# Attention scores as three passes over split queries and keys, in a two-layer graph kernel

**Trace summary.** The page is one execution under the profiler, slowest core; times in us unless marked ns, Lnnn a source line. Parts: engine busy times, 40 slices in busy tenths (PEclk is TensorE's granted clock), DMA queues, the critical chain, the costliest instruction groups (busy, mean ns, idle before and its releaser), DMA issues.

```text
span 3098.5 us, 78637 instructions
## 1 busy us (share of the span) xinstructions
PE 3011.6 (97%) x26980; PEld 2705.9 (87%) x26980; DVE 2245.4 (72%) x4975; ACT 2427.6 (78%) x6218; POOL 1885.4 (61%) x1747
## 2 busy tenths in 40 slices
PE   6899999999999999999999999999999999999996
PEld 5788988988988988988888888888888889889885
DVE  5677777777777777777777777777777777777763
ACT  3688888788788778878878878878878888887874
POOL 3356666666666666665665665665665665666664
PEclk9999999999999999999999999999999999999998
DMA  3000010010010010100100100100100100100100
GB/s 145 25 29 27 24 34 27 24 34 27 24 34 20 30 30 20 34 30 21 34 27 24 34 27 24 34 27 24 34 27 24 34 27 24 34 27 24 34 12 15
DMA packets 101943, 93.54 MB, mean 30 GB/s; under 512 B 14736, under 2 KB 101008, under 8 KB 101776
## 3 DMA queue, kind: packets, MB, share of 16 engines
q1 hardware_dynamic: 101904, 93.00, 9.6%
HBM read 76.17 MB, written 16.78 MB: 30 GB/s over the span
## 4 chain that ended last, share of the span: by engine, by line
PE 86%; DVE 6%; issue 3%; ACT 3%; POOL 1%; DVEq 0%; DMA 0%; POOLq 0%; SPq 0%; ACTq 0%
PE ps_f L291 11%; PE ps_f L293 10%; PE ps_f L292 10%; PE ps_ao L497 8%; PE ps L291 5%; PE ps L292 5%; PE ps L293 5%; PE ps L477 4%; PE ps L487 4%; PE ps_ao L544 4%; PE ps_g L293 3%; PE ps_g L292 3%; PE ps_g L291 3%; ACT norm L701 2%; PE ps_ao L291 2%
## 5 line engine op out<-in xcount | busy, mean ns | idle before, releaser
L1046 POOL TENSOR_TENSOR hid_lo<-hid_full,hid_hi 128x512 fp32r<-128x512 f32 x512 | 692.0, 1355 | 364.5 <-ACT hid_hi L664 345.6
L1023 POOL TENSOR_TENSOR rstd<-vareps,neg_half 128x2 f32<-128x2 f32 x256 | 217.8, 851 | 612.1 <-DVE vareps L836 612.1
L291 PE MATMUL ps_f<-down_w_hi,hid_hi 128*128 128x256 f32 x2048 | 588.4, 287 | 1.2 <-POOL hid_lo L1046 1.1
L292 PE MATMUL ps_f<-down_w_lo,hid_hi 128*128 128x256 f32 x2048 | 570.5, 279 | 0.0
L293 PE MATMUL ps_f<-down_w_hi,hid_lo 128*128 128x256 f32 x2048 | 569.9, 278 | 0.0
L681 ACT ACTIVATE prob<-ps,s_least 128x256 f32<-128x256 f32 x1024 | 468.7, 488 | 6.2 <-DVE s_least L884 5.3
L291 PEld LDWEIGHTS ps_f<-down_w_hi,hid_hi 128*128 128x128 f32 x2048 | 385.5, 188 | 23.3 <-issue 19.9
L884 DVE TENSOR_REDUCE s_least<-ps 128x4 f32<-128x1024 f32 x256 | 309.8, 1210 | 120.1 <-PE ps L477 120.0
L293 PEld LDWEIGHTS ps_f<-down_w_hi,hid_lo 128*128 128x128 f32 x2048 | 388.3, 190 | 0.0
L292 PEld LDWEIGHTS ps_f<-down_w_lo,hid_hi 128*128 128x128 f32 x2048 | 385.8, 188 | 0.0
L664 ACT ACTIVATE hid_hi<-hid_full 128x512 fp32r<-128x512 f32 x512 | 323.7, 632 | 16.2
(11 more groups left out here) (161 smaller groups left out, 9572.1 us busy)
## 6 DMA issues: line engine op xcount, KB each, us to landing
adj_in<-adj_keys SPq DMA_DIRECT2D x128, 256.0 KB, 2.8
xT_in<-x_features SPq DMA_DIRECT2D x64, 256.0 KB, 2.7
norm<-x_nodes SPq DMA_DIRECT2D x64, 256.0 KB, 2.7
out_nodes<-norm SPq DMA_DIRECT2D x64, 256.0 KB, 2.1
row_vectors<-all_row_vectors SPq DMA_DIRECT2D x1, 1536.0 KB, 10.8
raw_up<-L_w_ff SPq DMA_DIRECT2D x1, 1024.0 KB, 8.6
raw_down<-L_w_ff SPq DMA_DIRECT2D x1, 1024.0 KB, 10.9
raw_v<-L_Wv SPq DMA_DIRECT2D x4, 256.0 KB, 9.7
```

Of the source, the lines that this page charges most:

```text
L291: nc.tensor.matmul(ps_out, left[0], right[0], start=first, stop=False)
L292: nc.tensor.matmul(ps_out, left[0], right[1], start=False, stop=False)
L1046: pool.tensor_tensor(hid[1][:, 2 * m:2 * m + 2, :], hid_full[:, 2 * m:2 * m + 2, :], value(hid[0][:, 2 * m:2 * m + 2, :]), ALU.subtract).t ...
```

**Timings so far.**

| What | Value |
|---|---|
| Time, median of 3 runs (lowest to highest) | 3101.42 us (3101.06 to 3105.77) |
| Span of the profiled execution | 3098.5 us |
| PE busy | 3011.6 us, 97% |
| DVE / ACT / POOL busy | 72% / 78% / 61% |
| Share of PE in the chain that ended last | 86% |
| Granted TensorE clock | nine tenths or more in 39 of 40 slices |
| fp32 score matmuls (L477) | 146.6 us busy, 2048 records |
| DVE idle until the score matmuls end | 120.0 us in 69 waits |
| ACT idle until queries and keys are there (L670) | 190.3 us in 128 waits |

**Computes.**

```python
h, dh = (H, Dm // H)                                    # 8 heads of 32 features
q = (src @ Wq + bq).reshape(Bb, Nn, h, dh).transpose(0, 2, 1, 3)
k = (src @ Wk + bk).reshape(Bb, Nn, h, dh).transpose(0, 2, 1, 3)
scores = jnp.einsum('bhid,bhjd->bhij', q, k) / np.sqrt(dh)
attn = jax.nn.softmax(scores, axis=-1)
...
ff = jax.nn.gelu(x @ W1 + b1, approximate=False) @ W2 + b2
```

**Modification.** The queries and keys are stored by ScalarE as fp32r high parts (`qk[0]`), and VectorE makes the low parts (`qk[1]`) from PSUM, the bias and the high parts. The scores are three passes of fp32r matmuls over 32 rows, 24 in a call. TensorE waits for the low parts. A quarter of the layer 1 down projection, `pe_down(pe, d, 1, 1, 0)`, stands ahead of the first half's scores and no longer between `pe_turn(c, 0)` and `pe_gat_rows`. VectorE's second mask product is cut in two around the low parts.

```diff
+        qk = (qk_hi, sb("qk_lo", [P, 2, C, N], f32r))
...
             if hg == 0:
-                pe.wait_ge(*qk_set(g, 4))
+                pe.wait_ge(*qk_lo_set(g, 4))
...
             for i in range(C):
-                for h in range(HG):
-                    rows = slice(h * DH, (h + 1) * DH)
-                    last = nc.tensor.matmul(ps1[:, h, i * N:(i + 1) * N], qk[rows, 0, hg, nodes(i)],
-                                            qk[rows, 1, hg, :], start=True, stop=True)
+                for part, (q, k) in enumerate(((qk[0], qk[0]), (qk[0], qk[1]), (qk[1], qk[0]))):
+                    for h in range(HG):
+                        rows = slice(h * DH, (h + 1) * DH)
+                        last = nc.tensor.matmul(ps1[:, h, i * N:(i + 1) * N], q[rows, 0, hg, nodes(i)],
+                                                k[rows, 1, hg, :], start=(part == 0), stop=(part == 2))
...
             if ff1:
                 pe_down(pe, d, 1, 0, 1)
+            if ff1:
+                pe_down(pe, d, 1, 1, 0)
             if ff0:
                 pe_scores(pe, a, 0)
             if gat:
                 pe_turn(pe, c, 0)
-            if ff1:
-                pe_down(pe, d, 1, 1, 0)
             if nxt:
                 pe_gat_rows(pe, e)
                 pe_gat_cols(pe, e)
...
-                    act.activation(qk[:, b, c, :], ps1[:, b, c * N:(c + 1) * N], ACT.Identity,
+                    act.activation(qk[0][:, b, c, :], ps1[:, b, c * N:(c + 1) * N], ACT.Identity,
...
+        def dve_qk_lo(dve, g):
+            for b in range(2):
+                dve.wait_ge(*qk_set(g, C * (b + 1)))
+                for c in range(C):
+                    dve.scalar_tensor_tensor(out=qk[1][:, b, c, :], in0=ps1[:, b, c * N:(c + 1) * N],
+                                             scalar=qk_bias[:, b, c:c + 1], in1=value(qk[0][:, b, c, :]),
+                                             op0=ALU.add, op1=ALU.subtract).then_inc(qk_lo_set.sem, 1)
...
             if att1:
-                dve_mask(dve, b, 1)
+                dve_mask(dve, b, 1, (0,))
+            if ff0:
+                dve_qk_lo(dve, a)
+            if att1:
+                dve_mask(dve, b, 1, (1,))
```

More of the change, by code:

```diff
@@ L132, in adj_seq_kernel @@
         ao, rec_rows, rec_wide = sb("ao", [P, C, N]), sb("rec_rows", [P, C, N]), sb("rec_wide", [P, 2, C, P])
-        qk = sb("qk", [P, 2, C, N])
+        qk_hi = sb("qk_hi", [P, 2, C, N], f32r)
         late_norm = [sb(f"norm{n}", [P, C, D]) for n in (1, 2, 3)]
@@ L140, in adj_seq_kernel @@
         att_s, score = staged_pair("att_s", "score", [P, C, N])
-        rest_of_row(3, 3)
+        rest_of_row(3, 2)
         wh = tuple(t[:, :, 0:WE] for t in pair("wh", [P, C, WIDE]))
@@ L226, in adj_seq_kernel @@
         gate_t, gate_p = event("gate_t", 0), event("gate_p", 0)
-        qk_done, qk_set = event("qk_done", 2), event("qk_set", 4)
+        qk_done, qk_set, qk_lo_set = event("qk_done", 2), event("qk_set", 4), event("qk_lo_set", 4)
         v_done, v_set = event("v_done", 2), event("v_set", 2)
@@ L897, in mask_pair, with dve_mask @@
                 op0=op, op1=ALU.mult)
-        def dve_mask(dve, g, hg):
+        def dve_mask(dve, g, hg, pairs):
             if hg == 0:
                 dve.wait_ge(*adj1_loaded(g, 16))
-            for m in range(2):
+            for m in pairs:
                 dve.wait_ge(*probT_set(g, hg * HG + 2 * m + 2))
@@ L941, in dve_body @@
                 dve_rec(dve, b, 0, 0)
-                dve_mask(dve, b, 0)
+                dve_mask(dve, b, 0, (0, 1))
                 dve_rec(dve, b, 0, 1)
```

**Forecast.** The prediction took TensorE, busy 97% of the span, to bound the kernel. It added a 56 us wait to 3101 us and took off 13 us for quicker scores: 3144 us, stated as 3143, range 3115 to 3178 in 8 cases of 10.

**Outcome.** Run time went up by 2.6%.

The changed kernel takes 3182.22 us, the median of 4 runs (3180.62 to 3184.34), beside 3102.38 us for the kernel before in the same comparison: a ratio of 1.0258, 95% interval 1.0245 to 1.027. It is 80 us slower.

The account below looks back on a forecast made before the run.

Parts of the forecast that it names:

- the largest term of the sum: TensorE's new wait ahead of the columns part of the graph product: 0.9 us over some 62 rounds, 56 us.
- 3101 + 56 - 13: Whole kernel: 3101 us before, plus 56 us of new wait, minus 13 us gained in the scores, giving 3144 us.
- The wait for the transposed values: Columns part of the graph product: without the moved quarter, TensorE waits 0.9 us for the low part, 56 us in all.
- That nothing later takes the wait in: TensorE after the columns part: no later wait there absorbs the new one, so all 56 us come out.
- The price of a three-pass call: Scores on TensorE: a call shrinks by 0.1 to 0.2 us, counted as 0.1 in each of 128 calls, 13 us.
- The possibility that a pair of weight load and matmul can't come faster than the 67 ns: Scores on TensorE: weight loads or issue hold each pair to 67 ns, so 24 take 1.6 us; no chance given.
- The low parts of queries and keys: VectorE, ahead of the scores: some 0.4 us for each half, hidden while the moved quarter holds TensorE.

**Why the prediction was wrong.**

The prediction was 3143 us, 3115 to 3178; measured were 3182. The direction and the largest term of the sum were right. The sum was not, because a term was missing.

**The main cause.** Two costs that lie beside the split itself add up to more than it gives. The quarter of the down projection, moved ahead of the scores, no longer fills the time in which ScalarE and VectorE turn the transposed values into a high and a low part. Moved alone in the kernel before, it made the time 3161.4 us instead of 3101.2. The second cost is in a line of the diff that the prediction did not price: the spacer (an unused stretch of SBUF) ahead of `wh` and `hT` was cut by 64 bytes, and the passes that stream these tiles became slower. Cut alone in the kernel before, it made 3147.3 us; put back in the changed kernel, 3182.2 us went to 3144.9. The scores as three passes give back about 19 us (0.319 us in each of 60 rounds of the loop).

**The failed step: the sum "3101 + 56 - 13" has no term for the moved tiles.** It held the order and the scores, and so put at nothing, without a reason, any change of pace of TensorE's other passes. The line that cuts the spacer was in the diff. In five of the seven blocks of a round that stream `hT` or `wh`, the passes stood 113 to 115 ns apart before and about 119 ns after. That is 0.55 us more a round, and the mean duration of their records grew by only 3 to 6 ns (276 to 279 before, 281 to 283 after, for the groups that hold no first pass behind other work). With the spacer put back the changed kernel took 37 us less, 3144.9 us. That this lies within 2 us of the prediction's 3143 is in part luck: the wait cost 60 us and not 56, the scores gave 19 and not 13, and some 4 us more went at the start of the kernel, ahead of the steady rounds. The trace of the kernel before could not show the cost of the spacer, but the line called for a term, or a wider range.

**The wait for the transposed values: right, and slightly too small.** The prediction had TensorE come to the columns part of the youngest graph's product (`pe_gat_cols`) 1.13 us after the start of the transposes and find the transposed values' low part ready at 2.02, 0.9 us later, over some 62 rounds: 56 us. The trace of the changed kernel shows the low part ready 2.01 us after the transposes began, and the columns part starting about 0.86 us later than it would straight behind the rows part. The first pass behind the wait then stands 0.22 us from the second instead of 0.12, which the prediction did not count. With the quarter moved alone the kernel took 60 us more. That nothing later takes the wait in was right.

**The price of a three-pass call: right in kind.** Foreseen for a call of the scores (four heads) was a gain of 0.1 to 0.2 us, counted as 0.1; it was 0.16. The possibility that a pair of weight load and matmul can't come faster than the 67 ns at which the fp32 records stood did not come true: 24 pairs take 0.92 us with all that surrounds them, and four heads of one pass start 0.117 us after the last four. The Trainium skill, page "TensorEngine Tiling (Array Packing)", section Key Properties, says that different tiles can load weights and multiply in parallel; the trace agrees, as a group of four 32-row passes takes 0.117 us and one pass over 128 rows 0.113 us.

**The low parts of queries and keys: right.** The prediction had them hidden behind the moved quarter. VectorE makes a piece of 128 by 256 in 0.48 us (foreseen 0.4), the two pieces of the keys in 0.88, and is done 0.96 us ahead of the scores. With the quarter back in its old place they are not hidden: the scores wait 0.6 us a round. So either order has a wait, and with both the order and the places as before, the split kernel takes 3127.0 us, still 25 more than the kernel before.

**What stays open.** Why 64 bytes matter. Moving `hT` and `wh` alone costs 38 us, so it is mostly their own place. But the place does not settle the pace of a block by itself. One block that streams `hT` stood at 118 ns a pass before the change and after it, and at 114 ns in the split kernel with order and places as before. Passes of the down projection, whose operands never moved, also changed pace: in the changed kernel from 113 to 118 ns in some blocks and from 118 to 113.5 in another, and not in the same blocks in every kernel. No run here tells what sets that. The Trainium skill, page "SBUF — State Buffer", section Operand start alignment, asks of an operand's start that it be a multiple of its element size. Both places keep that rule, and the runs show that of two such places one costs 38 to 46 us more here.

**What to carry to other kernels.**

Before a block is moved to hide a new wait, find what it hides now: measure the chain that runs beside it (here 2.0 us) against what would be left in its place (here 1.2 us). When a change adds a tile, list every tile whose address moves, and price that as a term of its own; a run with only the addresses changed is quick to make. And compare the distances of starts, not the durations of records: a slower pace of matmuls shows in no wait, and here in no duration of the timeline (0.28 us before and after), only as 3 to 6 ns in the means.

**What the runs showed of the hardware.**

- Moving `wh` and `hT` (and all behind them) by 64 bytes, from 192 to 128 bytes past a multiple of 256, cost 46 us of 3101 with the instructions and their order as before; moving these two alone cost 38 us. The passes that stream them went from 113 to 115 ns apart to about 119 in five of seven blocks of a round. The value passes of 512 columns, which load `hT` and stream weights, got slightly quicker: from 251 to 247 ns.
- 32-row fp32r passes run four at once: a group of four starts 0.117 us after the last one, and a call of 24 takes 0.92 us where eight fp32 matmuls (16 records) took 1.07.
- The first pass behind an idle stretch of 0.69 us stood 0.22 us from the second, where the others stood 0.12 apart, at the full granted clock (1.00). An idle stretch is not needed for it: straight behind the transposes it was 0.21 us in the kernel before (1532.03 to 1532.24 in its timeline) and in the changed one.
